# A graph network on one core: edge rows turned by DMA transposes, four slots of gathered rows, separate banks for the scores

## The diff under test

The transposes leave TensorE. ScalarE rounds the normalized rows to float16 as they lie (`eh`), VectorE forms the rest (`el`) in the same layout, and SyncE issues one DMA transpose of 128 x 1024 float16 for each, from on-chip memory to on-chip memory, into `xh` and `xl`, which now hold eight turned blocks of 128 x 128; the first layer reads every second block. Gathered rows get four slots in place of two, and GpSimd gates a step's rows two steps behind its gathers. The first tile's scores stay in banks 6 and 7, the second tile's move to banks 0 and 1, and both are seeded early in the step. ScalarE does the relus of blocks 0, 2, 4, 6 and 7 and VectorE those of 1, 3 and 5. The orders of work on each engine change as the lists show.

```diff
-        u_idx = tmp("u_idx", [P, 2, 2, 4], I32)
-        u_hc = [tmp(f"u_hc{s}", [P, 4, 2 * U]) for s in range(2)]
+        GS = 4
+        u_idx = tmp("u_idx", [P, GS, 2, 4], I32)
+        u_hc = [tmp(f"u_hc{s}", [P, 4, 2 * U]) for s in range(GS)]
...
-        xh = [tmp(f"xh{s}", [P, 2, 512], F16) for s in range(2)]
-        xl = [tmp(f"xl{s}", [P, 2, 512], F16) for s in range(2)]
+        eh = [tmp(f"eh{s}", [P, 4 * D], F16) for s in range(2)]
+        el = tmp("el", [P, 4 * D], F16)
+        xh = [tmp(f"xh{s}", [P, 8, P], F16) for s in range(2)]
+        xl = [tmp(f"xl{s}", [P, 8, P], F16) for s in range(2)]
+        SB = ((6, 7), (0, 1))
+        ACT_M, DVE_M = (0, 2, 4, 6, 7), (1, 3, 5)
...
-        u_in = [sem(f"u_in{s}") for s in range(2)]
+        u_in = [sem(f"u_in{s}") for s in range(GS)]
...
-        names = ("v_stat v_mv v_sd v_r v_nb v_x t_ready t_high t_low w1_ready act_hid dve_hid w2_ready "
+        names = ("v_stat v_mv v_sd v_r v_nb v_x t_high t_low w1_ready act_hid dve_hid w2_ready "
...
-        (v_stat, v_mv, v_sd, v_r, v_nb, v_x, t_ready, t_high, t_low, w1_ready, act_hid, dve_hid, w2_ready,
+        (v_stat, v_mv, v_sd, v_r, v_nb, v_x, t_high, t_low, w1_ready, act_hid, dve_hid, w2_ready,
...
+        h_turned = [sem(f"h_turned{s}") for s in range(2)]
+        l_turned = [sem(f"l_turned{s}") for s in range(2)]
...
                 def fetch(u, s):
-                    if after(u, 2):
-                        pool.wait_ge(u_in[s], (u - s) * 32)
-                        pool.wait_ge(u_sum, u - 1)
+                    if after(u, GS):
+                        pool.wait_ge(u_in[s], (u - s) * 16)
+                        pool.wait_ge(u_sum, u - (GS - 1))
...
                 def gate(u, s):
-                    pool.wait_ge(u_in[s], (u - s) * 32 + 64)
+                    pool.wait_ge(u_in[s], (u - s) * 16 + 64)
...
-                skewed(pool, US, 2, [(gate, 1), (fetch, 0)])
+                skewed(pool, US, GS, [(gate, 2), (fetch, 0)])
...
             def _(sp):
...
+                def turn_h(u, s):
+                    sp.wait_ge(t_high, u + 1)
+                    if after(u, 2):
+                        sp.wait_ge(w1_ready, u * 8 - 8)
+                    sp.sem_inc(sp_hop, 1)
+                    sp.dma_start_transpose(xh[s][:, :, :], eh[s][:, :]).then_inc(h_turned[s], 16)
+                def turn_l(u, s):
+                    sp.wait_ge(t_low, u + 1)
+                    if after(u, 2):
+                        sp.wait_ge(w1_ready, u * 8 - 8)
+                    sp.sem_inc(sp_hop, 1)
+                    sp.dma_start_transpose(xl[s][:, :, :], el[:, :]).then_inc(l_turned[s], 16)
                 def keep_f(u, s):
...
-                skewed(sp, US, 2, [(keep_f, 4), (keep_o, 4), (keep_x, 0), (load_h, 2)])
+                skewed(sp, US, 2, [(load_h, 2), (keep_o, 4), (turn_l, 1), (keep_f, 4), (keep_x, 0), (turn_h, 0)])
...
                 def norm(u, s):
...
-                        act.wait_ge(t_ready, u - 1)
+                        act.wait_ge(t_low, u - 1)
...
                 def high(u, s):
-                    act.wait_ge(t_ready, u + 1)
+                    act.wait_ge(v_x, u * 4 + 4)
...
-                        act.wait_ge(w1_ready, u * 8 - 8)
-                    for c in range(2):
-                        a.activation(xh[s][:, c, :], bank[c][:, :], ACT.Copy, scale=X_UP).then_inc(t_high, 1)
+                        act.wait_ge(h_turned[s], (u - s) * 8)
+                    a.activation(eh[s][:, :], u_x[s][:, :, :].rearrange("p k d -> p (k d)"), ACT.Copy, scale=X_UP)\
+                        .then_inc(t_high, 1)
...
                 def seed(u, b):
-                    if isinstance(u, int) and u + b == 0:
-                        act.wait_ge(opened_s, 1)
+                    if isinstance(u, int) and u == 0:
+                        act.wait_ge(opened_s, b + 1)
...
-                        act.wait_ge(at_read, u * 4 + 2 * b)
+                        act.wait_ge(at_read, u * 4 + (2 * b - 2))
...
-                        a.activation(bank[6 + k][:, 0:AB // 2], ab1b[:, o:o + AB // 2], ACT.Copy).then_inc(s_seeded, 1)
+                        a.activation(bank[SB[b][k]][:, 0:AB // 2], ab1b[:, o:o + AB // 2], ACT.Copy).then_inc(s_seeded, 1)
...
                 def relu_6(u, s):
...
+                def relu_7(u, s):
+                    relu(u, 7)
                 def features_0(u, s):
...
-                skewed(act, US, 2, [(norm_o_0, 3), (norm_o_1, 3), (seed_0, 3), (features_0, 3), (relu_0, 2),
-                                    (features_1, 3), (root, 0), (relu_2, 2), (norm, 0), (relu_4, 2), (norm_o_2, 3),
-                                    (seed_1, 3), (high, 1), (norm_o_3, 3), (relu_6, 2)])
+                skewed(act, US, 2, [(norm_o_0, 3), (norm_o_1, 3), (seed_0, 3), (seed_1, 3), (features_0, 3), (relu_0, 2),
+                                    (features_1, 3), (root, 0), (relu_2, 2), (norm, 0), (relu_4, 2), (high, 0),
+                                    (norm_o_2, 3), (norm_o_3, 3), (relu_6, 2), (relu_7, 2)])
...
             def _(dve):
...
-                def stat(u, s):
+                def stat(u, q):
+                    s = q % 2
...
-                    v.tensor_tensor(u_h[s][:, :, :], u_hc[s][:, :, U:U + D], u_hc[s][:, :, 0:D], ALU.add)\
+                    v.tensor_tensor(u_h[s][:, :, :], u_hc[q][:, :, U:U + D], u_hc[q][:, :, 0:D], ALU.add)\
...
-                def low(u, s):
-                    for c in range(2):
-                        dve.wait_ge(t_high, u * 2 + (c + 1))
-                        v.scalar_tensor_tensor(out=xl[s][:, c, :], in0=bank[c][:, :], scalar=X_UP,
-                                               in1=xh[s][:, c, :], op0=ALU.mult, op1=ALU.subtract)\
-                            .then_inc(t_low, 1)
-                def turn_feat(u, s, part):
+                def low(u, q):
+                    s = q % 2
+                    dve.wait_ge(t_high, u + 1)
+                    if after(u, 1):
+                        dve.wait_ge(l_turned[1 - s], (u + s) * 8)
+                    v.scalar_tensor_tensor(out=el[:, :], in0=u_x[s][:, :, :].rearrange("p k d -> p (k d)"),
+                                           scalar=X_UP, in1=eh[s][:, :], op0=ALU.mult, op1=ALU.subtract)\
+                        .then_inc(t_low, 1)
+                def turn_feat(u, q, part):
+                    s = q % 2
...
-                                               scalar=rec[:, bass.ds(u * 2 + b, 1), 2], in1=bank[6 + k][:, 0:AB // 2],
+                                               scalar=rec[:, bass.ds(u * 2 + b, 1), 2], in1=bank[SB[b][k]][:, 0:AB // 2],
...
                 def relu_5(u, s):
...
-                def relu_7(u, s):
-                    relu(u, 7)
                 def last(u):
...
-                skewed(dve, US, 2, [(stat, 0), (feat_1, 4), (relu_1, 2), (scale, 0), (most_so_far, 3), (feat_0, 3),
-                                    (relu_3, 2), (dots_0, 3), (last_feat, 3), (relu_5, 2), (low, 1), (dots_1, 3), (relu_7, 2)])
+                skewed(dve, US, GS, [(low, 1), (stat, 0), (feat_1, 4), (relu_1, 2), (scale, 0), (most_so_far, 3), (feat_0, 3),
+                                    (relu_3, 2), (dots_0, 3), (last_feat, 3), (relu_5, 2), (dots_1, 3)])
...
             def _(pe):
...
-                def turn(u, s):
-                    pe.wait_ge(v_x, u * 4 + 4)
-                    if after(u, 1):
-                        pe.wait_ge(t_low, u * 2)
+                def hid_free(u, m):
+                    t, m = (u, m - 2) if m > 1 else (u - 1, m + 6)
+                    if m in ACT_M:
+                        pe.wait_ge(act_hid, t * 5 + (ACT_M.index(m) + 1))
...
-                        pe.wait_ge(rows_read, 4)
-                    for c in range(2):
-                        for k in range(4):
-                            ins = t_.transpose(bank[c][:, k * P:(k + 1) * P], u_x[s][:, k, c * P:(c + 1) * P],
-                                               ident[:, :])
-                    ins.then_inc(t_ready, 1)
+                        pe.wait_ge(dve_hid, t * 3 + (DVE_M.index(m) + 1))
                 def hidden(u, s, m):
...
-                        pe.wait_ge(t_low, u * 2 + 2)
+                        pe.wait_ge(h_turned[s], (u - s) * 8 + 16)
...
-                        pe.wait_ge(act_hid if m % 2 == 0 else dve_hid, u * 4 + m // 2)
+                        hid_free(u, m)
...
+                        if m == 0 and xx is xl:
+                            pe.wait_ge(l_turned[s], (u - s) * 8 + 16)
...
-                            ins = t_.matmul(bank[2 + m % 2][:, :], w[:, c, m * P:(m + 1) * P], xx[s][:, c, :],
+                            ins = t_.matmul(bank[2 + m % 2][:, :], w[:, c, m * P:(m + 1) * P],
+                                            xx[s][:, :, :].rearrange("p (k c) e -> p c k e", c=2)[:, c, :, :],
...
                 def features(u, k):
...
-                        pe.wait_ge(act_hid, u * 4 + 4)
```

(25 more changed lines are left out.)

## What the kernel has to compute

```python
# x (50000, 256); src, dst (25000,), sorted by dst; all float32
neighbor_sum = segment_sum(x[dst], src, n); deg = maximum(segment_sum(1, src, n), 1)
mean_nb = neighbor_sum / deg
gate = sigmoid(gate_weight * node_vec + gate_bias)[:, None]
x = layernorm(x + (1 - gate) * ((x + mean_nb) * 0.5 @ W_mean + b_mean)
                + gate * concat([x @ W_ego + b_ego, mean_nb @ W_nb + b_nb]))
# four attention heads, W1 256x256, W2 256x64, A1 129x129, A2 129x1
feats = relu(x @ W1 + b1) @ W2 + b2
hid = relu(concat([feats[src], feats[dst], edge_weight]) @ A1 + ab1)
e = leaky_relu(hid @ A2 + ab2, 0.2); w = exp(e - max(e))
pooled = segment_sum(w * feats[dst], src, n) / (segment_sum(w, src, n) + 1e-10)
out = layernorm(x + heads side by side(pooled))
```

## Where the time went without the edit

| | |
|---|---|
| time, median of 3 executions | 3507.16 us (3505.36 to 3517.62) |
| the profiled execution: its time / its span | 3514.56 us / 3512.7 us |
| TensorE busy | 3038.4 us (86%) |
| VectorE busy | 2566.3 us (73%) |
| ScalarE busy | 1858.3 us (53%) |
| GpSimd busy | 1780.8 us (51%) |
| memory traffic | 188 GB/s over the span |

### Profiler output for the unedited kernel

One profiled execution on the slowest core, in us unless ns is written; L12 is line 12 of the kernel. 1 busy time (PEld: TensorE's weight loads), 2 busy tenths in 40 slices (PEclk: granted clock), 3 DMA queues, 4 the chain that ended last, 5 costly groups with the idle time before them and its releaser, 6 DMA issues. The chain is left out here.

```text
span 3512.7 us, 58191 instructions
## 1 busy us (share of the span) xinstructions
PE 3038.4 (86%) x15785; PEld 1837.1 (52%) x15785; DVE 2566.3 (73%) x8794; ACT 1858.3 (53%) x4210; POOL 1780.8 (51%) x1689
## 2 busy tenths in 40 slices
PE   7777878778888889599999999999999999996665
PEld 4444545445555555355555555555555555553332
DVE  7777766674444445688888888888888888878876
ACT  3333433334444445266666666666666666656775
POOL 3555455546666664454444444444444444404665
PEclk9899989989999999799999999999999999998988
DMA  6666766544544455455555555555555555536774
GB/s 200 206 217 202 258 231 202 193 142 167 167 165 166 161 168 168 134 182 187 185 186 185 184 182 179 179 186 184 182 186 188 185 179 179 179 108 222 237 220 149
DMA packets 343600, 648.29 MB, mean 185 GB/s; under 512 B 43230, under 2 KB 250762, under 8 KB 343462
## 3 DMA queue, kind: packets, MB, share of 16 engines
q1 hardware_dynamic: 261174, 411.39, 34.8%
q0 software_dynamic: 75744, 232.45, 20.9%
q10 hardware_dynamic: 6544, 2.89, 0.4%
HBM read 338.64 MB, written 322.05 MB: 188 GB/s over the span
## 5 line engine op out<-in xcount | busy, mean ns | idle before, releaser
L1021 PE MATMUL bank<-w_node,xT 128*128 128x384 f32 x1564 | 600.1, 514 | 23.4 <-ACT bank L637 21.7
L1216 POOL TENSOR_TENSOR u_hc<-u_hc 128x1536 f32<-128x1536 f32 x98 | 270.4, 2759 | 676.6 <-DVE u_h L1379 560.2
L1581 PE MATMUL bank<-xh,w1h 128*128 128x512 f16 x1568 | 468.9, 381 | 11.8 <-DVE xl L1406 5.3
L1581 PE MATMUL bank<-xl,w1h 128*128 128x512 f16 x1568 | 467.8, 380 | 0.0
L1581 PE MATMUL bank<-xh,w1l 128*128 128x512 f16 x1568 | 467.8, 380 | 0.0
L1400 DVE TENSOR_SCALAR hidT<-bank,b1c 128x512 f32<-128x512 f32 x392 | 294.3, 751 | 209.4 <-PE bank L1581 203.7
L1293 ACT ACTIVATE hidT<-bank,b1c 128x512 f32<-128x512 f32 x392 | 269.2, 687 | 276.8 <-PE bank L1581 192.9
L724 DVE SCALAR_TENSOR_TENSOR H<-bank,gates,X 128x256 f32<-128x256 f32 x391 | 187.3, 479 | 297.3 <-PE bank L1021 149.3
L1021 PEld LDWEIGHTS bank<-w_node,xT 128*128 128x128 f32 x1564 | 293.3, 201 | 187.2 <-ACT bank L637 29.3
L1596 PE MATMUL bank<-hidT,w2f 128*64 128x256 f32 x3136 | 360.1, 381 | 32.6 <-issue 32.4
L1347 ACT ACTIVATE o_row<-h_row,row_nb,row_r 128x256 f32<-128x256 f32 x390 | 222.3, 594 | 280.2 <-DMA h_row<-hc_tab 280.1
(11 more groups left out here) (301 smaller groups left out, 6068.4 us busy)
## 6 DMA issues: line engine op xcount, KB each, us to landing
hc_tab<-H SPq DMA_DIRECT2D x78, 960.0 KB
er<-edge_tab SPq DMA_DIRECT2D x98, 512.0 KB
X<-in_x SPq DMA_DIRECT2D x78, 640.0 KB
h_row<-hc_tab SPq DMA_DIRECT2D x97, 512.0 KB
out_x<-o_row SPq DMA_DIRECT2D x97, 512.0 KB
hc_tab<-zero_row SPq DMA_DIRECT2D x10, 4032.0 KB
hc_tab<-zero_row SPq DMA_DIRECT2D x9, 3840.0 KB
edge_tab<-u_x SPq DMA_DIRECT2D x98, 256.0 KB
```

The lines of the kernel that those rows point to most:

```text
L1021: ins = t_.matmul(p[:, 0:384], xT[t // 2 % XR][:, t % 2, c * P:(c + 1) * P], w_node[:, c, :], start=False, stop=c == 1, skip_group_check=True)
L1216: g.tensor_tensor(c, c, u_hc[s][:, :, MULT:MULT + 3].unsqueeze(3).to_broadcast([P, 4, 3, P]), ALU.mult).then_inc(u_scaled, 1)
L1581: ins = t_.matmul(bank[2 + m % 2][:, :], w[:, c, m * P:(m + 1) * P], xx[s][:, c, :], start=n == 0, stop=n == 5)
```

## Measured

Run time went down by 3.7%.

| | before | changed |
|---|---|---|
| median (8 executions each) | 3506.72 us | 3378.64 us |
| range | 3501.12 to 3517.62 us | 3366.0 to 3385.21 us |
| profiled execution: span | 3512.7 us | 3367.0 us |

The ratio is 0.9626, interval 0.9607 to 0.9644: 3.7% faster, 128 us.

The account below looks back on a forecast made before the run. The prediction took TensorE, 97.8% busy, to bound the edge steps; -86 us (transposes) - 15 (idle time) + 8 (filling) = -93 us gave 3,414 us, with 3,385 to 3,460 us in 8 of 10 cases.

Parts of the forecast that it names:

- The transposes: TensorE in the edge steps: taking the eight f32 transposes off saves 0.88 us a step, 86 us over 98 steps.
- The idle time: TensorE ahead of the second layer: moving VectorE's last-read hidden block to ScalarE saves 0.15 of 0.35 us a step, 15 us.
- Filling: Start of the edge steps: the longer pipeline, rounding then a transfer ahead of the first product, costs perhaps 8 us once.
- Banks, slots and the order of gathers change no wait that ends last today: Edge steps: these parts of the change were given no term in the sum of gains and costs.
- The rival outcome, slower: Edge steps: turning at a sixth of the gathers' rate makes DMA bound at 20.2 us, about 3,815 us; slower had chance 0.15.
- The price of the DMA transposes: DMA engines, each step: two 256 KB transfers take 1.8 us at the gathers' rate, 11.2 of 16.05 us in all, which fits.

## Afterwards

### Why the prediction was wrong: idle time and filling mis-sized, and separate banks and four slots counted at nothing

**The main cause of the 128 us.** TensorE sets the pace of the 98 edge steps before and after. Its step fell from 17.17 to 15.88 us on average, and 97 intervals of 1.29 us are 125 us. A steady step lost two things: the eight transposes on TensorE, 0.88 us, and most of the idle gap ahead of the second layer, 0.51 us before and 0.10 after. Together they are 1.29 us. TensorE's busy time went from 489 to 500 of 500 us.

**The transposes (forecast 0.88 us a step, 86 us): right in size, but only in this kernel.** The timeline of the kernel before carried the number: from the start of the transposes to the next product. It came in full because other parts of the change, which the forecast counted at nothing, kept new waits away; more on them below.

**The idle time (forecast 0.15 us a step, 15 us): the step that failed.** I saw 0.35 us of idle time ahead of the second layer and counted less than half of it, with no reason given. What went is 0.41 us, 40 us in all. The gap came from the relu of block 7 standing on VectorE's list behind the second tile's scores: with that relu alone moved to ScalarE the gap was 0.09 us, and the steady step fell from 17.13 to 16.74 us. An idle time of the engine that sets the pace, in every step, counts in full once its cause is removed.

**Filling (forecast +8 us): the second term that was off.** From TensorE's first work in the stage to the first second layer took 57.2 us before and 55.4 after. With the relu alone moved it took 55.0 and with the TensorE transposes left out 58.5, so the 1.8 us are inside what such traces differ by, and filling cost nothing that can be seen. The rounding and the transfer did not come on top of the old path but took the place of a longer one: from VectorE's first sum of rows to the first product took 11.9 us, and 14.0 before. The sum itself came 3.1 us sooner, at 19.2 us into the stage in the three traces with four slots and at 20.8 to 22.6 in the five with two. With four slots the gathers of a second step go ahead of the first gating, which starts 11.8 us into the stage in place of 9.6. In the kernel before it fell beside VectorE's scaling of the weights, where two small operations took 2.70 and 1.20 us, beside 0.17 each in the changed kernel:

```profile
1438.99 2.75 POOL L1216 TENSOR_TENSOR u_hc<-u_hc 128x1536 f32<-128x1536 f32 x1 [3.67 <-DMA u_hc<-hc_tab,u_idx]
```

```profile
1439.06 2.70 DVE L1521 TENSOR_SCALAR w_most<-w_most 128x8 f32<-128x8 f32 x1
```

The 25 us too few in the idle time and the 10 us too many here make up the 34 us between the forecast 93 and the 127 of the traces. The idle time alone would have left the forecast at 3,389 us, barely inside the range.

**"Banks, slots and the order of gathers change no wait that ends last today", and so counted at nothing: nearly true of that kernel, and misleading.** In the kernel before they touch only a few long steps. Once the transposes are gone, the gain hangs on them:
- With the TensorE transposes left out and nothing else changed, the time fell by 23 us, not by 86. TensorE came 0.88 us sooner to the second tile's scores and lost 0.89 us there, as ScalarE seeded their banks late.
- With shared banks put back into the changed kernel, and the seed behind the relu of block 4, the step was 16.26 us, a ratio to before of 0.978 instead of 0.963.
- With two slots of gathered rows and gating one step behind put back, the step was 18.18 us on average and the kernel 3.1% slower than before. Gating began 9.7 us after VectorE had freed the rows, where it began 0.18 us after in the kernel before. With shared banks as well it was 5.4% slower.

That these waits were not there before was right; the trace of the kernel before also shows how little was to spare. For the seed (ScalarE) of the second tile's scores (TensorE) it was 0.21 us in every step, and the change brings TensorE there 0.88 us sooner:

```profile
2408.92 0.68 ACT L1313 ACTIVATE bank<-ab1b 128x258 f32<-128x258 f32 x2
...
2409.81 1.07 PE L1606 MATMUL bank<-a1f,catT 128*128 128x129 f32 x8
```

For the gathers it was 1.0 us (median of 82 steps), and the change takes 1.3 us off the step. With two slots and gating one step behind, GpSimd's own round is gating, issuing four gathers, waiting for them, and gating again. From the start of a gating to the last packet of the next step's gathers took 16.0 us on average in the kernel before, and 0.2 us more to the next gating. So with gathers that land as they did there, two slots give no less than about 16.1 us a step on average (an estimate from these two), above the 15.86 reached. How they land is not fixed, though: in the changed kernel, with four slots, it was 4.2 us after their last issue, 5.8 before. With two slots in the changed kernel the same stretch took 17.6 us: the gathers landed 6.7 us after their last issue, and issuing and gating were slower too. The rival outcome, slower, was thus two buffers away, and not by the DMA engines being full: their share there was 0.80.

**The price of the DMA transposes (forecast 1.8 us of all engines a step): half.** It was 3.7 us: 9.4 us before, 13.2 after. The 1.8 us that I took from the gathers' rate fit plain copies of the same bytes, which brought it to 11.3. Yet copies in place of the transposes left the time alone (ratio 0.964 beside 0.963), so this miss cost nothing: 13.2 of 15.86 us still fit. The Trainium skill, Advanced Engine Details and Errata, section X-Bar Transpose (TRN2), says that transpose DMAs on this chip are as fast as regular ones. Here the trace does not agree: from one on-chip buffer to another, 256 KB at a time, they held the engines twice as long.

**Left open.** Whether two slots would do with plain copies, that is what part of the extra 1.7 us in GpSimd's round comes from turning and what part from the extra bytes, was not tried. With four slots the gathers landed 4.2 us after their last issue with turning and with copies alike. What comes from the four slots and what from gating two steps behind was not taken apart, nor was a seed placed earlier with shared banks tried. Whether the relu of block 7 had to move in the changed kernel is not shown either: with the TensorE transposes left out the gap closed without that.

### What to carry to other kernels

Where one engine is 98% busy, removing its work pays in full only if all that it meets afterwards is ready sooner too. For each wait that does not end last today, ask by how much: here 0.21 us for a seed and 1.0 us for the gathers, with 1.3 us to be taken off the step. Add up every other engine's own round against the step aimed at, not against the step of today: here GpSimd's was about 16.1 us beside 15.86. Where a buffer's refill waits for another engine's list, ask whether the buffer or the order of that list ends last. Count an idle gap of the pacing engine whole if the change removes its cause.

### What the runs showed of the hardware that I had not expected

Turning by DMA cost twice the engine time of copying, and moved in many small packets: 104,536 packets on the hardware queue in 500 us, 47,399 with copies, for the same 66 MB.

VectorE slowed while GpSimd gated rows. With two slots in the changed kernel, when the gathers came late and gating fell on other work of VectorE, a sum of 128 x 8 that takes 0.17 us took 2.54, and ended as GpSimd's product did (timeline, first GpSimd and then VectorE):

```profile
2443.56 2.76 POOL L1223 TENSOR_TENSOR u_hc<-u_hc 128x1536 f32<-128x1536 f32 x1 [7.22 <-DMA u_hc<-hc_tab,u_idx]
```

```profile
2443.80 2.54 DVE L1468 TENSOR_TENSOR score<-d_slot,ab2b 128x8 f32 x1
```

The dot products of the scores took 499 ns on average there and at most 2,883 ns, and those that no gating overlapped at most 363; in the changed kernel none fell beside gating, and they took 290 ns, at most 338. The Trainium skill, SBUF — State Buffer, section SBUF: two separate sides, states that GpSimd and a VectorE operation with two on-chip inputs take turns at a shared pair of ports, for a whole instruction each; the trace agrees, as both slowed operations have two such inputs, while in the changed kernel the transposes of features and the relus, with one such input or none, kept their 437 and 750 ns beside gating. GpSimd can be the one that waits: the smaller product of its gating, which takes 1.27 us, took 2.11 in the same step. Two inputs are not needed, though: the operation of 128 x 8 that took 2.70 us in the kernel before, beside a gating of 2.75, has a single on-chip input.
